# A fused layer norm and graph convolution kernel: the statistics of each group's fourth batch move from VectorE to ScalarE

### Which function is being tuned?

```python
h = relu((x - mean(x, -1)) / sqrt(var(x, -1) + 1e-5))      # layer norm over 1024, then relu
A = construct_adj(h, 8)       # 1024 x 1024 graph of top-9 columns of the outer product of mean features
g = relu((A / deg) @ (h.T @ W.T + b1))                     # W = adj, 256 x 256
g = (A / deg) @ (g @ W.T + b2)
out = x + g.T
```

### What was edited?

The fourth batch of each group from batch 15 on (15, 19, 23, 27 and 31) is summed by ScalarE: one `Copy` pass per row block with an accumulator gives the sum, one `Square` pass with the mean as bias gives the variance. The passes write their full-size output, which nobody reads, into the `onehot` buffer of the other parity. They stand in quarter 3 of ScalarE's order, while VectorE's statistics of that batch stood in quarter 4. The load of that batch is issued behind the wait for the group's last store, and no longer behind the first store of the next group. The new semaphores and tiles are left out below.

```diff
+        def on_scalar(n):
+            return n >= NX and n == ends(GROUP[n]) - 1
+        def by_vector(n):
+            return sum(not on_scalar(m) for m in range(n + 1))
...
@@ sync
             for n in range(B):
                 sp.wait_ge(done, NH * (n + 1))
                 sp.dma_start(out_v[n], xs[:, n % NX]).then_inc(stored[n % NX], 16)
-                if n >= 1 and n - 1 + NX < B:
-                    sp.wait_ge(stored[(n - 1) % NX], 16 * ((n - 1) // NX + 1))
-                    load(n - 1 + NX)
+                last = n == ends(GROUP[n]) - 1
+                for m in ([] if n == FIRST[GROUP[n]] else [n - 1]) + ([n] if last else []):
+                    if m + NX < B:
+                        sp.wait_ge(stored[m % NX], 16 * (m // NX + 1))
+                        load(m + NX)
...
@@ scalar
             def root(n):
                 if not is_batch(n):
                     return
-                act.wait_ge(mv_done, KC * (n + 1))
+                if on_scalar(n):
+                    act.wait_ge(act_vars, KC * scalar_count(n))
+                else:
+                    act.wait_ge(mv_done, KC * by_vector(n))
...
+            def scalar_stats(g, n):
+                if not is_batch(n):
+                    return
+                done_before, junk = scalar_count(n) - 1, onehot[:, (g + 1) % 2]
+                for k in range(KC):
+                    act.wait_ge(x_in[n % NX][k], 16 * (n // NX + 1))
+                    if g > 0 and k == 0:
+                        act.wait_ge(l2_ps, NH * ends(g - 1))
+                    act.activation(junk, xs[:, n % NX, k], ACT.Copy, accum_out=sums[:, 0, k:k + 1]
+                                   ).then_inc(act_sums, 1)
+                    act.wait_ge(act_sums, 2 * KC * done_before + k + 1)
+                act.activation(mv[:, n % RB, :, 0], sums[:, 0], ACT.Copy, scale=1.0 / N).then_inc(act_means, 1)
+                act.activation(minus[:], sums[:, 0], ACT.Copy, scale=-1.0 / N).then_inc(act_means, 1)
+                act.wait_ge(act_means, 2 * (done_before + 1))
+                for k in range(KC):
+                    act.activation(junk, xs[:, n % NX, k], ACT.Square, bias=minus[:, k:k + 1],
+                                   accum_out=sums[:, 1, k:k + 1]).then_inc(act_sums, 1)
+                    act.wait_ge(act_sums, 2 * KC * done_before + KC + k + 1)
+                for k in range(KC):
+                    act.activation(mv[:, n % RB, k, 1:2], sums[:, 1, k:k + 1], ACT.Copy, scale=1.0 / N
+                                   ).then_inc(act_vars, 1)
...
                 make_h(n, 1)
                 split_rows(2 * g + 1)
                 root(FIRST[g] + 10)
+                scalar_stats(g, FIRST[g] + 11)

                 n = front(g, 3)
...
@@ vector
             def classes(g):
                 dve.wait_ge(topk, TK * (g + 1))
+                if g > 1 and on_scalar_in(g - 1):
+                    dve.wait_ge(act_sums, 2 * KC * on_scalar_in(g - 1))
...
                 n, us = front(g, 3), units(g, 3)
                 if to:
                     classes(g + 1)
-                stats(first + 11, 0)
                 final(*us[0][1:])
...
-                stats(first + 11, 1)
                 if to:
                     rows_w(2 * (g + 1))
-                mean_var(first + 11)
                 final(*us[1][1:])
                 root_inverse(first + 11)
                 h_lo(n, 1)
```

More of the change, by code:

```diff
@@ L134, in gnn_kernel @@
         mv = sb("mv", [P, RB, KC, 2])
+        sums = sb("sums", [P, 2, KC])
+        minus = sb("minus", [P, KC])
         std = sb("std", [P, RB, KC])
@@ L197, in gnn_kernel @@
         mv_done = sem("mv_done")
+        act_sums = sem("act_sums")
+        act_means = sem("act_means")
+        act_vars = sem("act_vars")
         std_ready = sem("std_ready")
@@ L287, in means_bank, with on_scalar_in @@
             return pm if half == 1 and g < 2 else pf
+        def on_scalar(n):
+            return n >= NX and n == ends(GROUP[n]) - 1
+        def on_scalar_in(g):
+            return sum(on_scalar(n) for n in range(min(FIRST[g] + NX, B)))
+        def by_vector(n):
+            return sum(not on_scalar(m) for m in range(n + 1))
         def hold(dve, s, value, column):
@@ L494, in root, with scalar_count @@
                     return
-                act.wait_ge(mv_done, KC * (n + 1))
+                if on_scalar(n):
+                    act.wait_ge(act_vars, KC * scalar_count(n))
+                else:
+                    act.wait_ge(mv_done, KC * by_vector(n))
                 act.activation(std[:, n % RB], mv[:, n % RB, :, 1], ACT.Sqrt, bias=eps[:]
                                ).then_inc(std_ready, 1)
+            def scalar_count(n):
+                return n + 1 - by_vector(n)
+            def scalar_stats(g, n):
[19 more added lines that the diff above has]
+                                   ).then_inc(act_vars, 1)
             def h_chunk(n, k):
@@ L892, in mean_var @@
                     return
-                hold(dve, stats_done, NH * KC * (n + 1), 0)
+                hold(dve, stats_done, NH * KC * by_vector(n), 0)
                 for k in range(KC):
```

### What did one profiled run look like?

The page is one execution under the profiler, slowest core; times in us unless marked ns, Lnnn a source line. Parts: engine busy times, 40 slices in busy tenths (PEclk is TensorE's granted clock), DMA queues, the critical chain, the costliest instruction groups (busy, mean ns, idle before and its releaser), DMA issues.

```text
span 521.3 us, 7368 instructions
## 1 busy us (share of the span) xinstructions
PE 452.1 (87%) x2188; PEld 202.3 (39%) x2188; DVE 427.6 (82%) x782; ACT 266.7 (51%) x561; POOL 206.0 (40%) x873
## 2 busy tenths in 40 slices
PE   0546597859997999998999899999999899999995
PEld 0112242324343444444444344444444444444442
DVE  6899777899879997999899997999799957853362
ACT  4874467244792567544872387456764453114200
POOL 2525445424266137442537135612734241414100
PEclk9985998989999999999999999999999999999998
DMA  8970000066300880067304770088006400250044
GB/s 332 365 317 1 2 0 2 1 217 224 124 2 32 292 313 10 0 236 261 151 0 134 251 262 1 22 303 292 32 1 218 171 16 1 98 225 2 0 161 162
DMA packets 18808, 68.20 MB, mean 131 GB/s; under 512 B 1744, under 2 KB 2384, under 8 KB 18768
## 3 DMA queue, kind: packets, MB, share of 16 engines
q1 hardware_dynamic: 18768, 67.73, 35.3%
HBM read 34.17 MB, written 33.55 MB: 130 GB/s over the span
## 4 chain that ended last, share of the span: by engine, by line
DVE 45%; PE 22%; issue 11%; ACT 10%; POOL 8%; POOLq 2%; DMA 1%; SPq 0%; ACTq 0%; DVEq 0%
PE ps L359 18%; DVE bn L887 10%; DVE hl L909 7%; DVE xs L922 7%; DVE hl L915 7%; ACT hf L505 4%; POOL gat L694 4%; ACT hl L514 3%; PE ps L371 3%; ACT hl L526 2%; DVE idx L945 2%; POOLq L691 2%; DVE kind L954 1%; DVE fv L937 1%; DVE fv L949 1%
## 5 line engine op out<-in xcount | busy, mean ns | idle before, releaser
L359 PE MATMUL ps<-hl,wh 128*128 128x512 f16 x1024 | 308.9, 384 | 27.4 <-DVE wl L1076 11.3
L359 PE MATMUL ps<-hl,wl 128*128 128x512 f16 x512 | 196.1, 383 | 0.0
L359 PEld LDWEIGHTS ps<-hl,wh 128*128 128x128 f16 x1024 | 98.3, 99 | 153.4 <-issue 18.2
L505 ACT ACTIVATE hf<-xs,nbias,rstd 128x1024 f32<-128x1024 f32 x64 | 78.9, 1233 | 77.9 <-POOL nbias L680 72.8
L915 DVE SCALAR_TENSOR_TENSOR hl<-ps,hl 128x1024 f16<-128x1024 f32 x64 | 77.7, 1215 | 32.1 <-ACT hl L526 31.8
L526 ACT ACTIVATE hl<-ps 128x512 f16<-128x512 f32 x128 | 74.7, 591 | 49.8 <-PE ps L371 49.8
L909 DVE TENSOR_TENSOR hl<-hf,hl 128x1024 f16<-128x1024 f32 x64 | 77.3, 1209 | 21.8 <-ACT hl L514 21.7
L922 DVE SCALAR_TENSOR_TENSOR xs<-ps,sc,xs 128x1024 f32<-128x1024 f32 x64 | 80.2, 1264 | 9.5 <-PE ps L371 9.1
L887 DVE BATCH_NORM_STATS2 bn<-xs 128x6 f32<-128x512 f32 x128 | 81.8, 679 | 4.5 <-DMA xs<-x_dram 4.5
L359 PEld LDWEIGHTS ps<-hl,wl 128*128 128x128 f16 x512 | 50.5, 99 | 61.8 <-issue 2.5
L670 POOL TENSOR_TENSOR nw<-r 128x2 f32<-128x2 f32 x32 | 14.2, 445 | 148.6 <-DVE r L902 148.5
(11 more groups left out here) (127 smaller groups left out, 416.4 us busy)
## 6 DMA issues: line engine op xcount, KB each, us to landing
xs<-x_dram SPq DMA_DIRECT2D x64, 512.0 KB, 6.9
out_dram<-xs SPq DMA_DIRECT2D x32, 1024.0 KB, 5.0
wt<-adj_t_dram SPq DMA_DIRECT2D x1, 256.0 KB, 10.3
b1r<-b_row_dram SPq DMA_DIRECT2D x1, 128.0 KB, 10.4
b2r<-b_row_dram SPq DMA_DIRECT2D x1, 128.0 KB, 11.6
cs<-consts_dram SPq DMA_DIRECT2D x1, 86.5 KB, 10.1
b<-b_dram SPq DMA_DIRECT2D x1, 1.0 KB, 10.4
```

The source lines that it names most:

```text
L359: pe.matmul(ps[i % 3][:, m], w[:, k, o], hl[:, slot, part, k, cols], start=(k == 0 and w is wh and part == 0), stop=False)
L505: act.activation(hf[:, c % NHF], xs[:, n % NX, k], ACT.Relu, bias=nbias[:, n % RB, k:k + 1], scale=rstd[:, n % RB, k:k + 1], accum_out=s_a ...
```

### How fast was the old version?

| | |
|---|---|
| median of 3 runs | 523.2 us (522.42 to 524.5) |
| profiled execution, its own time | 523.16 us |
| its span | 521.3 us |
| mean granted TensorE clock | 0.974 |
| TensorE matmul busy | 452.1 us (87%) |
| VectorE busy | 427.6 us (82%) |
| ScalarE busy | 266.7 us (51%) |
| GpSimd busy | 206.0 us (40%) |
| `bn_stats`, line 887, 128 of them | 81.8 us, 679 ns of one |
| x loads: 64 of 512 KB | 6.9 us to landing |
| stores: 32 of 1024 KB | 5.0 us to landing |

### Faster or slower?

Faster: a run takes 1.6% less time than it did.

| | before | changed |
|---|---|---|
| median | 522.81 us (4 runs) | 514.52 us (4 runs, 513.03 to 514.93) |
| ratio | | 0.984, 95% interval 0.9811 to 0.9869 |
| span of the profiled execution | 521.3 us | 513.0 us |
| VectorE busy | 427.6 us | 415.5 us |
| ScalarE busy | 266.7 us | 292.0 us |

The account below looks back on a forecast made before the run. TensorE was taken as the bound, VectorE close behind. Closing two TensorE waits returns 1.64 us in each of five groups, 8.2 us: 523.2 - 8.2 = 515.0 us, range 511 to 520 us.

Parts of the forecast that it names:

- the closed waits: TensorE's waits of 0.69 and 0.95 us on VectorE's fourth quarter both close: 1.64 us per group, in five groups.
- at most 2.2 us per group: Full group stage: 57 us against about 54.8 us at TensorE's denser rate; the most a lighter VectorE can return.
- two things that TensorE waited for: Behind VectorE's fourth-quarter bn_stats: the class counts (0.69 us idle) and the final pass freeing a PSUM tile (0.95 us).
- the earlier transfer: The x tile's load follows the early store, lands before ScalarE's passes and meets no other traffic of weight.
- ScalarE's cost: Four passes of about 1.25 us, four tiny operations and semaphore waits, about 6.6 us, fit ScalarE's 6.82 us idle gap.
- The rival case: ScalarE's passes need 9.5 us, overrun by 2.7 us; net loss 0.8 us per group, 527 us; slower by over 0.5%: 0.06.
- VectorE's saving: Fourth quarter: 4 x 0.64 us of bn_stats plus about 0.35 us of aggregation, together 2.9 us, in five steady groups.
- TensorE's two small waits of the third quarter: The small waits of the third quarter stay; the prediction gives them no size.

### Why was the prediction right, and where it was off?

Forecast were 515.0 us and a gain of 8.2 us; measured were 514.52 us and 8.3 us. The main cause of the gain is that two pairs of bn_stats and their aggregation left VectorE's fourth quarter: a group of four batches (half the time between the first stores of two groups that lie two apart) fell from 56.62 to 54.69 us, and took 56.64 us when the same instructions were put back on VectorE. The prediction had this cause. It had the wrong engine as the bound, it mis-sized the closed waits and the work of both engines, and its sum came out by luck.

The limit. The prediction named TensorE as the bound with VectorE close behind, and at most 2.2 us per group to be had. That has the two the wrong way round. In the kernel before, the chain of work that ended last has no instruction of TensorE between 187 and 410 us. It goes over VectorE, GpSimd and ScalarE, and the two pairs of bn_stats and the aggregation of the fourth quarter stand in it (start, duration, work):

```profile
231.64 1.19 DVE bn L887 x2
...
236.14 1.20 DVE bn L887 x2
...
238.68 0.16 DVE mv L895
```

In the changed kernel they are gone from it, and ScalarE's `rb` has come in:

```profile
234.12 0.41 DVE rt L1058
234.55 0.42 ACT rb L590
235.00 0.50 DVE lw L1064
```

Here too it has no TensorE from 187 up to 337 us; behind that it is mostly TensorE. With the second batch's statistics left out of the changed kernel too, a group took 54.26 us, and the chain is TensorE's but for 4.8 us per group over VectorE. So VectorE's chain set the 56.62 and the 54.69 us, and TensorE's, with 54.26 us (the prediction had read 54.8 us), stood 2.36 us behind the first and 0.43 us behind the second. TensorE's idle times were where the lateness of VectorE showed, so that reading them still led to the right instructions. The 2.36 us are the most that these runs gave back, a little more than the forecast's 2.2 us, and they are not shown to be the end of it: TensorE still idled 0.76 us per group there.

The cause. It said that the bn_stats in VectorE's fourth quarter stood ahead of two things that TensorE waited for. Both waits closed, and the cause is shown: with ScalarE's statistics in place and the same bn_stats put back on VectorE besides, the kernel took 523.08 us, a group took 56.64 us, and the two waits of 0.68 and 0.96 us were there again. With the new load order alone it took 523.05 us, so the earlier transfer gives nothing by itself. And with all the statistics kept on VectorE, but moved into quarter 2, where it idled for ScalarE, it took 515.55 us: nearly all of the gain comes from the place that was cleared, and ScalarE is only one of the ways to clear it.

The size of the term. The prediction put 1.64 us per group on the closed waits, the sum of the two idle times, 0.69 + 0.95. They were worth 1.93 us. One matmul of 512 columns lasts 0.38 us in these records, but two in a row take 0.60 us together, so the second starts about 0.21 us after the first and hides 0.17 us of it. A wait is counted from the end of the matmul ahead of it; without the wait the next one would have started 0.17 us before that end. Each closed wait is therefore worth its idle time and 0.17 us more: 1.64 + 2 x 0.17 = 1.98 us. The two traces bear this out from start to start of the same matmuls: from the last one-hot product to the class counts took 1.29 us before (234.52 to 235.81) and 0.43 us now, and from the next one-hot products to the matmul behind them 1.55 us before (238.49 to 240.04) and 0.49 us now, together 1.92 us; the second wait did not close wholly, 0.06 us of it are left. The same 1.9 us is what VectorE's chain lost, as said below. The Trainium skill states the two parts in "TensorE: Matmul & The Clock Gate", sections "Single matmul latency" and "Back-to-back issue gap": (398 + N) / 2.4 ns for a lone matmul, and N / 2.4 + 2.5 ns between two when weight loads are left out of account; at N = 512 that is 379 and 216 ns. This trace agrees with a median of 379 ns, and with 2.59 us for twelve in a row, 216 ns each, although each has a weight load of its own here. For such a stream with weight loads the second section states about 131 ns at N = 512; this trace does not agree, and the measured 216 ns stands.

The sum, by luck. The prediction took 1.64 us from each of five groups, 8.2 us. Five groups at 1.93 us are 9.7 us, which would have been a forecast of 513.5 us. The profiled execution of the changed kernel lost 1.5 us of it before the change acts at all: the stage-opening matmul that starts at 134.73 us before starts at 136.22 us after. The two stretches behind this (us, then busy time of each engine, granted clock, DMA share, GB/s), of the kernel before:

```profile
78.00:91.00 13.00, 9.82 (x63) 3.79 (x61) 9.12 (x19) 9.39 (x21) 7.64 (x28) 0.87 0.01 2
104.00:117.00 13.00, 7.58 (x30) 3.66 (x28) 12.85 (x25) 6.31 (x10) 3.40 (x12) 0.87 0.59 208
```

and of the changed kernel:

```profile
78.00:91.00 13.00, 9.55 (x55) 3.42 (x54) 9.06 (x18) 9.40 (x21) 7.42 (x26) 0.74 0.00 1
104.00:117.00 13.00, 7.26 (x25) 3.43 (x25) 12.89 (x24) 6.26 (x10) 4.32 (x18) 0.74 0.52 178
```

The granted clock is 0.74 in place of 0.87, with the same code in both: more of each stretch was spent at 1.2 GHz and less at 2.4 GHz. TensorE had just stood idle there, 3.2 to 3.5 us at 84 us and 5.42 us at 112 us. Eight kernels that do the same work up to this point, with one trace each, passed this matmul between 133.25 and 136.22 us. As the kernel before alone spread from 519.81 to 524.86 us in 19 runs, the start most likely varies from run to run; no kernel has two traces that would show it. In the two profiled executions the term that was too small and this loss cancel: 9.7 - 1.5 = 8.2 us, and their spans differ by 8.3 us. The Trainium skill says in "TensorE: Matmul & The Clock Gate", section "What's actually happening", that the number of matmuls at the low clock varies from run to run for one kernel; the 3 us between these starts fit that, though each is of another kernel.

ScalarE's cost. The prediction gave 6.6 us to ScalarE's new work and 6.82 us to the idle time that it was put into, "with nothing to spare". It took 5.5 us (a copying pass and its accumulator read 1.16 us from start to start, a squaring one 1.28 us, where 1.25 us and a semaphore wait each had been assumed), and 1.41 us of the gap is left. With the passes left out, a group took 54.68 us in place of 54.69 us: they cost nothing. The rival case, in which these passes need 9.5 us and overrun the gap to 527 us in all, did not come about; no row had shown 9.5 us. The Trainium skill has the length of such a pass in "ScalarE: Activation LUTs", section "What ACT_TABLE_LOAD costs": 186 ns + 0.833 ns per element, 93 ns more with an operand from a tile; an estimate worked out from this is 1.04 and 1.13 us for 1024 elements. The trace shows 1.04 to 1.06 us for the copy and 1.15 us for the squaring with its bias.

VectorE's saving. The prediction took 2.9 us from VectorE, 1.64 us of it to be gained and the rest to turn "mostly" into idle time for ScalarE. Both parts were mis-sized. The time between two of VectorE's marks around quarter 4, the third quarter's last final pass and the first bn_stats of the next group, fell by 1.95 us (13.97 to 12.02 us). What was taken out weighed 2.6 us there and not 2.9 us, as two bn_stats in a row overlap: two pairs of 1.2 us and 0.2 us of aggregation. 0.48 us of it became a new wait of `lw` for ScalarE's `rb`, in each group; under 0.2 us are left that weren't followed further. TensorE's two small waits of the third quarter (0.22 and 0.52 us) stayed, as forecast.

### What carries over to other kernels?

The busiest engine need not be the bound: TensorE was busy for 87% of the span, and the chain that set the steady groups did not touch it. When the busiest engine waits for another one, look at what stands ahead of the awaited instruction in that engine's order, and move whatever can be done elsewhere: with its total work unchanged, VectorE gave back 1.74 us per group by doing the same four bn_stats in a gap of its own, against 1.93 us when ScalarE took them over. Price the gap by the engine's idle rows, and what a closed TensorE wait returns by its idle time plus the part of a matmul that pipelining hides. An idle time is usable only if what ends it doesn't depend on the work put ahead of it: a pair of bn_stats more, put before the aggregation on which ScalarE's square root waited, cost 0.95 us of its 1.19 us, although 2.07 us of idle time followed it.

### What did the runs show of the hardware?

- The group time agrees to about 0.02 us between profiled executions of kernels of like order (56.62, 56.64 and 56.64 us; 54.69 and 54.68 us, the same two groups in each), while the whole time of one kernel spreads over 5 us in 19 runs. A steady stage was the better measure of this small change than the median.
- ScalarE's accumulator read is an instruction of 0.19 us of its own, but a chain of such passes, each behind a wait for the one before, runs at one start per 1.16 us for passes of 1.04 us. In the kernel before, a pass of 1.06 us without such a read is followed by the next 0.96 us after its start (229.00 to 229.96 us), so the read and the wait together cost about 0.2 us.
